# A three-layer graph kernel on one core: an own place for rows of odd steps, another order of turns at layer 0's end, and another way to layer 1's Y

## The chip, the cores and the metric

One core of one Trainium2 chip runs the whole program. The metric is the device time of one execution in microseconds (us). Before the change it is 10283.37 us, the median of 3 runs (10282.08 to 10284.79).

## The reference

A graph of 12,500 nodes with 64 features has 412,500 edges, sorted by destination, each with one of 65 types.

```python
h = relu(layernorm(x))
h = h * clip(out_deg, 1) ** -0.5                      # layer 0
x = x + segment_sum(h[src], dst) * clip(in_deg, 1) ** -0.5
h = relu(layernorm(x))
for l in range(2):                                    # layers 1 and 2 of the kernel
    agg = segment_sum(h[src], dst * 65 + type)        # a mean per destination and type
    conv = relu(einsum("nrd,rdk->nk", agg / max(cnt, 1), W[l]) + h @ root[l] + bias[l])
    h = conv + relu(h @ res_W[l] + res_b[l])
return x + h
```

## The kernel before, in words

Nodes lie in 99 blocks of 128. A *step* is a piece of 33 x 128 edges of the sorted list that reaches into two neighbouring blocks; layers 1 and 2 have 98 steps. A step has three groups (j = 0, 1, 2) of 11 tiles of 128 edges. For a tile, POOL issues one indirect DMA (a *gather*) that fetches 128 rows of 64 floats by index, VectorE builds a one-hot matrix that says which node each edge goes to, and TensorE multiplies the two into PSUM sums. ScalarE copies the step's 33 index columns for POOL (`stage`, L999) and the finished sums to SBUF (`read_sums`, L1004); TensorE turns those into a block (`turn_block`, L1341).

**Layer 0** gathers rows of `h0_table`, but only for 42 of the steps (Q = 42: steps 0 to 41). The other 56 blocks are *counted*: TensorE makes a histogram of sources with one-hot matmuls (L1391), ScalarE and VectorE copy it to SBUF (L1048, L1835), and TensorE multiplies it with all node rows (L1399, `apply_part`). The work is laid out in *turns*. Each turn counts one block; a *gathering turn* also takes in one step's three groups (L1364). A *lone turn* has no gathered step. The order of turns is a tuple of ones (gathering) and zeros (lone): `BODY` = (1,0,1,1,1,0,1,1) runs six times in a loop after one first turn, and `LEAVING` follows with seven turns, five of them gathering. All engines go through the same order. In each turn ScalarE first reads the sums of the step before and stages the indices of step s + 1, then does this turn's copies.

The rows of layer 0 have one place, `rows`, with room for three groups (`ROOM[0]` = J = 3). So POOL's `gather_group` (L885 and on) waits for two counts: `idx_staged`, that the group's indices are there, and `agg_done`, that TensorE has summed the group that lay in the place before, three groups back. The one-hots of layer 0 have one place too. Layers 1 and 2 have a second place for odd steps in `w_raw`, so POOL may run two steps ahead there.

**Y.** Once a block's h is known, TensorE multiplies it with 67 matrices of 64 x 64 (65 types, root, residual): 4288 columns in 9 chunks of up to 512. ScalarE copies each chunk to `ystage`, which has two slots of three chunks, and SyncE saves a slot to `y_table` by DMA. The next layer's gathers fetch rows of that table, so the next layer's first gather waits until every save has landed (`all y saved`). In layer 0 a chunk is one f32 matmul of 64 rows; neighbouring chunks use the upper and the lower half of the array (`whole_chunk`, L1313) with weights `w_raw` kept whole in both halves. In layer 1 h and the weights are split into bf16 parts (VectorE: `split_h` per block, `split_w` once, five operations over 4288 columns) and a chunk is three bf16 matmuls added up (`transform_chunk`, L1292).

**Around the joints.** Layer 1's weights lie in `w1_table`; in the last turn of layer 0 SyncE loads them into `w_scr` in two DMAs (`load_weights_row_by_row`, L620) ahead of that turn's saves of Y; VectorE splits them after the last norm, and TensorE waits for the split (`w_ready`) before layer 1. In layers 1 and 2 one tile per step (two in layer 2) isn't gathered by POOL but fetched row by row by DMAs that SyncE and ScalarE issue (`load_rows`, L323).

## Time and profile before

| | us |
|---|---|
| median of 3 runs | 10283.37 |
| the profiled execution's own time | 10278.55 |
| span of its trace | 10276.7 |
| POOL busy | 7548.9 (73%) |
| VectorE busy | 5355.0 (52%) |
| TensorE matmuls busy | 4477.1 (44%) |
| ScalarE busy | 2249.7 (22%) |
| gathers, POOL's share of the chain that ended last | 64%, and 24% issue |

The trace is of one execution, in us from the first instruction. A busy share is a mean over stages with different limits, so it is read stage by stage: up to 458.61 us the tables are prepared, layer 0 gathers from 458.61 to 2316.89 us, layer 1 from 2367.31 to 6331.86 us, layer 2 from 6362.22 us to nearly the end. What a gather waits for is read from POOL's timeline: each row has the idle time before it in brackets and what ended it; "issue" means that nothing in the profile held it.

### The profile page before, as it was taken

The page shows a single profiled execution, that of the slowest core. Times are in us where ns is not written, and L with a number is a line of the kernel's source. Part 1 is how long each engine was busy: PE and PEld are TensorE (multiplying, and loading weights), DVE is VectorE, ACT ScalarE, POOL GpSimd, SP SyncE. Part 2 cuts the span into 40 slices and gives each one's busy share as a digit, 9 for nine tenths or more (in the row PEclk, how much of TensorE's full clock was granted, in tenths as well). Part 3 has the DMA queues.
Part 4 walks back from the last instruction along what each step waited for, and adds up shares of the span by engine and source line. Part 5 has one row for each costly group of instructions (what it writes and reads, how often), then busy time and mean ns, then how long its engine had stood idle before and what let it go on. Part 6 is the DMA issues. An engine that isn't in the chain of part 4 may idle for free.

```text
span 10276.7 us, 178961 instructions
## 1 busy us (share of the span) xinstructions
PE 4477.1 (44%) x38502; PEld 3253.0 (32%) x38601; DVE 5355.0 (52%) x19831; ACT 2249.7 (22%) x5858; POOL 7548.9 (73%) x8087
## 2 busy tenths in 40 slices
PE   4488888884444444444444443222222222222222
PEld 3366666662222222222222222222222222222222
DVE  9866666666667767767767765222222222222222
ACT  7855555551111111111111111000000000000000
POOL 6667777766777777777777776777777777777777
PEclk8899999996666666666666666555555555555555
DMA  3244444445444444444444443111111111111112
GB/s 89 63 139 149 147 147 147 148 136 171 146 149 143 145 149 143 145 148 139 149 148 141 147 148 120 30 29 29 29 29 29 29 29 29 29 29 29 29 29 41
DMA packets 534216, 1014.18 MB, mean 99 GB/s; under 512 B 242660, under 2 KB 289268, under 8 KB 532964
## 3 DMA queue, kind: packets, MB, share of 16 engines
q1 hardware_dynamic: 256500, 746.14, 20.0%
q0 software_dynamic: 251296, 259.66, 13.1%
q10 hardware_dynamic: 25872, 2.47, 0.3%
q8 instruction: 172, 2.82, 0.1%
q14 instruction: 376, 3.08, 0.1%
HBM read 557.66 MB, written 454.36 MB: 98 GB/s over the span
## 4 chain that ended last, share of the span: by engine, by line
POOL 64%; issue 24%; PE 5%; DVE 5%; ACT 1%; DMA 1%; POOLq 0%; DVEq 0%; SPq 0%; ACTq 0%
POOL rows L895 35%; POOL w_raw L895 28%; DVE ystage L1643 2%; PE block_ps L1399 1%; PE y_ps L1313 1%; ACT scr L1048 1%; PE y_ps L1391 1%; DVE onehot L1678 1%; PE sums_ps L1364 1%; DVE w_parts L1826 0%; DVE w_room L1826 0%; PE signs_ps L1313 0%; DMA rows<-h_table,idx_st 0%; DMA y_table<-ystage 0%; POOLq L496 0%
## 5 line engine op out<-in xcount | busy, mean ns | idle before, releaser
L895 POOL DMA_INDIRECT rows<-y_table,idx_st x3136 | 2961.6, 944 | 1036.6 <-issue 1036.6
L895 POOL DMA_INDIRECT w_raw<-y_table,idx_st x3163 | 2986.7, 944 | 964.9 <-issue 964.9
L1749 DVE TENSOR_SCALAR rr<-rr 128x64 f32<-128x64 f32 x198 | 41.3, 209 | 4073.5 <-PE block_ps L1341 4073.5
L1510 PE MATMUL sums_ps<-onehot,rows 128*64 128x64 f32 x6468 | 755.2, 313 | 2632.6 <-DMA rows<-y_table,idx_st 2557.9
L1510 PE MATMUL sums_ps<-w_raw 128*64 128x64 f32 x6424 | 751.4, 314 | 2542.0 <-DMA w_raw<-y_table,idx_st 2505.4
L895 POOL DMA_INDIRECT rows<-h_table,idx_st x1386 | 1323.9, 955 | 554.2 <-issue 435.3
L1510 PEld LDWEIGHTS sums_ps<-onehot,rows 128*64 128x64 f32 x6468 | 702.7, 222 | 2712.5 <-DMA rows<-y_table,idx_st 1607.7
L1510 PEld LDWEIGHTS sums_ps<-w_raw 128*64 128x64 f32 x6424 | 704.9, 224 | 2615.7 <-issue 2094.1
L999 ACT ACTIVATE idx_st<-edges 128x11 int32 (+1 forms) x714 | 140.7, 211 | 5545.0 <-PE sums_ps L1510 3061.9
L1688 DVE TENSOR_SCALAR_CACHE_REDUCE w_parts<-edges,step_key 128x384 bf16<-128x384 f32 x1568 | 850.7, 605 | 15.6 <-DVE step_key L1668 15.6
L1292 PE MATMUL y_ps<-scr,hT 128*128 128x512 bf16 (+1 forms) x2574 | 728.3, 428 | 111.7 <-ACT hT L1009 93.7
L1680 DVE TENSOR_SCALAR w_raw<-iota,step_rel,step_val 128x64 f32<-128x64 bf16 x3234 | 758.4, 338 | 12.3
L1680 DVE TENSOR_SCALAR onehot<-iota,step_rel,step_val 128x64 f32<-128x64 bf16 x3234 | 753.9, 336 | 19.5 <-PE sums_ps L1331 7.3
L1038 ACT ACTIVATE ystage<-y_ps 128x512 f32<-128x512 f32 (+1 forms) x891 | 505.2, 567 | 379.9 <-PE y_ps L1292 341.3
L1399 PEld LDWEIGHTS block_ps<-edges,scr 128*128 128x128 bf16 x5544 | 468.6, 139 | 165.2 <-issue 158.4
L1399 PE MATMUL block_ps<-edges,scr 128*128 128x192 bf16 x5544 | 515.3, 250 | 0.0
L1292 PEld LDWEIGHTS y_ps<-scr,hT 128*128 128x128 bf16 x2673 | 260.1, 114 | 554.3 <-issue 255.0
L1048 ACT ACTIVATE scr<-y_ps 128x396 bf16<-128x396 f32 x896 | 400.1, 500 | 152.8 <-PE y_ps L1391 141.0
L1688 DVE TENSOR_SCALAR_CACHE_REDUCE w_parts<-w_parts,step_key 128x384 bf16<-128x384 f32 x784 | 425.2, 607 | 0.0
L1024 ACT ACTIVATE ystage<-y_ps 128x512 f32<-128x512 f32 (+1 forms) x495 | 252.2, 542 | 549.3 <-PE y_ps L1313 406.8
L1835 DVE CAST scr<-deg_ps 128x396 bf16<-128x396 f32 x448 | 254.7, 569 | 211.6 <-PE deg_ps L1391 202.2
L1313 PE MATMUL y_ps<-w_raw,hT 64*128 64x512 f32 (+1 forms) x990 | 337.8, 622 | 20.2 <-ACT scr L1048 16.6
(238 smaller groups left out, 7495.9 us busy)
## 6 DMA issues: line engine op xcount, KB each, us to landing
y_table<-ystage SPq DMA_DIRECT2D x396, 768.0 KB
edges<-key_row SPq DMA_DIRECT2D x198, 832.0 KB
rows<-y_table SPq DMA_DIRECT2D x9408, 0.2 KB
y_table<-ystage SPq DMA_DIRECT2D x198, 608.0 KB
w_raw<-y_table ACTq DMA_DIRECT2D x6272, 0.2 KB
w_parts<-key_row SPq DMA_DIRECT2D x99, 832.0 KB
w_raw<-y_table,idx_st POOLq DMA_INDIRECT x3163
rows<-y_table,idx_st POOLq DMA_INDIRECT x3136, 2.5
```

The lines of the kernel that those rows point to most:

```text
L895: pool.indirect_dma_start(out=rows_of(l, u)[:, j, k, 0:D], out_offset=None, in_=table, in_offset=bass.IndirectOffsetOnAxis(ap=idx_of(l, u, ...
L1024: nc.scalar.activation(ystage[:, n % 2, o:o + y_cols(c)], y_banks[(at + c) % 4][:, 0:y_cols(c)], ACT.Copy).then_inc(y_read[0], 1)
L1038: nc.scalar.activation(ystage[:, n % 2, o:o + y_cols(c)], y_ps[c % 2][:, 0:y_cols(c)], ACT.Copy).then_inc(y_read[l], 1)
L1048: nc.scalar.activation(counts_at(half, f), hist_ps[f % 2][half][:, 0:FC * NBK], ACT.Copy)\
L1292: ins = nc.tensor.matmul(y_ps[c % 2][:, 0:n], hT[:, v, a // 2, :], parts_of[l][:, a, c * BANK:c * BANK + n], start=a == 0, stop=a == 2 and ...
L1313: ins = nc.tensor.matmul(bank[:, 0:n], hT_whole[v][half:half + D, :], w_raw[half:half + D, c * BANK:c * BANK + n], start=True, stop=not lastc)
L1399: ins = nc.tensor.matmul(block_ps[:, 0:3 * D], counts.rearrange("p (n h) -> p h n", h=NBK)[:, b, :], h_cols[:, b, :], start=b == 0, stop=b ...
L1510: ins = nc.tensor.matmul(sums_ps[u][0:width, c:c + W], rows_of(l, u)[:, j, k, 0:width], onehot_of(l, u)[:, j, k, :], start=False, stop=False)
L1643: ins = V.tensor_tensor(hist_oh[:, v, 0:k, c0:c1].rearrange("p k (n b) -> p k n b", b=2), iota_ps[:, 0:2 * n].rearrange("p (n b) -> p n b" ...
L1680: ins = V.tensor_scalar(to, iota[:, 0:W], step_rel[:, s_par[0], at], step_val[:, s_par[0], at], ALU.is_equal, ALU.mult)
L1688: ins = V.tensor_scalar(at, key_b[j][:, k * P:(k + 3) * P], step_key[:, s_par[0], j * K + k:j * K + k + 1], None, ALU.is_equal, ALU.add, a ...
L1835: V.tensor_copy(counts_at(half, 2 * k + e), hist_ps[e][half][:, 0:FC * NBK])\
```

## The change

Four edits go together.

1. **Own place.** Group 0 of odd steps of layer 0 gets rows in `w_scr` (`odd_rows`). Since group 0 thus alternates between two places, `gather_group` no longer waits for `agg_done` there. POOL fills the new place with ones beforehand (the 65th column counts edges), after the slots that lay there are saved.
2. **Turns apart.** `LEAVING` was (1,0,0,1,1,1,1) and becomes (1,0,1,1,0,1,1), on all engines.
3. **Layer 1's Y.** `transform1` and `emit_y1` take the place of `transform` and `emit_y`: nine f32 chunks in halves of the array over four PSUM banks, as in layer 0. VectorE writes h once (one operation in place of five) and splits nothing. In the last step all of a block's Y is done right behind group 0, and ScalarE reads the last sums behind the last part of Y.
4. **Weights.** The two weight loads leave the last turn of layer 0. They go to `scr`, on SyncE, after the first `agg_done` of layer 1 and the first row indices, ahead of the row loads; `split_w` at that place is gone, and TensorE waits for the loads themselves.

```diff
+        odd_rows = w_scr[:, YW:YW + K * (D + 1)].rearrange("p (k d) -> p k d", k=K)
+        def group_rows(l, u, j):
+            if l == 0 and u == 1 and j == 0:
+                return odd_rows
+            return rows_of(l, u)[:, j, :, :]
...
-        LEAVING = turns_from(0, 1 + BODIES * BG, 1 + BODIES * BH, (1,) + (0,) * ALONE + (1,) * (LAST - 1), 0)
+        leaving = []
+        for k in range(LAST):
+            between = max(LAST - 1, 1)
+            leaving += [1] + [0] * (-(-ALONE * (k + 1) // between) + (-ALONE * k // between) if k < between else 0)
+        LEAVING = turns_from(0, 1 + BODIES * BG, 1 + BODIES * BH, tuple(leaving), 0)
...
                 def last_turn(now):
                     sp.wait_ge(hist_put, NH * FILLS)
-                    load_weights_row_by_row()
                     save_y(0, now.n - 1, 1 - now.y, at=now.m + Q)
...
                     if l == 1:
-                        sp.wait_ge(w_ready[1], 1)
                         load_keys(J - 1, J - 1)
                     wait_alone(sp, agg_done[l], 1)
                     load_row_idx(sp, 0, 0, 0)
+                    if l == 1:
+                        load_whole_weights()
                     wait_alone(sp, row_placed[0], loads)
                     load_rows(sp, mybir.EngineType.SP, l, 0, 0, 2 * per_step)
...
+            for v in range(2):
+                pool.wait_ge(slots_saved[v], (GROUPS + 1 - v) // 2 * 16)
+            pool.memset(odd_rows, 1.0).then_inc(rows_centred, 1)
             pool.memset(flat(rows), 1.0).then_inc(rows_centred, 1)
...
                         wait_alone(pool, idx_staged[l], q + 1)
-                        wait_alone(pool, agg_done[l], q + 1)
+                        if l or j:
+                            wait_alone(pool, agg_done[l], q + 1)
...
+            def transform1(s, u, parts=range(YG)):
+                if 0 in parts:
+                    turn_whole_h(s, turned_late, 1)
+                    pe.wait_ge(hT_ready[1], s + 1)
+                for c in [c for g in parts for c in range(g * SG, min(g * SG + SG, YC))]:
+                    whole_chunk(s, c, 0, YC * u, 1)
...
-                        pe.wait_ge(w_ready[l], 1)
+                        pe.wait_ge(w_loaded[1], 16 * 2)
...
                             if j == 0:
                                 turn_block(l, s, u)
+                                if l < 2 and last:
+                                    transform1(s, u)
                             if ends:
-                                if l < 2:
-                                    transform(l, s, Y_AFTER[j - 1][1:])
                                 turn_block(l, S, 0)
...
+                if l == 1 and not stored:
+                    dve.wait_ge(hT_done[1], s + 1)
+                    V.scalar_tensor_tensor(h_twice.rearrange("p (a d) -> p a d", a=2),
+                                           agg[:, :].unsqueeze(1).to_broadcast([P, 2, D]), 0.0,
+                                           rr[:, par, D:2 * D].unsqueeze(1).to_broadcast([P, 2, D]), ALU.max, ALU.add)\
+                     .then_inc(h_ready[1], 1)
+                    return
...
-                split_w(1, w_scr[:, 0:YW], 2)
```

**POOL, layer 0's loop over two steps** (`idx_staged0` and `agg_done0` are the two counts; `h_table` the table of layer 0). Before, the odd step:

```order
L495 ISA
L895 DMA rows<-h_table,idx_st 128x64 [waits idx_staged0,agg_done0]
L895 DMA rows<-h_table,idx_st 128x64 x10
L495 REGISTER_ALU
L895 DMA rows<-h_table,idx_st 128x64 [waits idx_staged0,agg_done0]
L895 DMA rows<-h_table,idx_st 128x64 x10
L495 REGISTER_ALU
L895 DMA rows<-h_table,idx_st 128x64 [waits idx_staged0,agg_done0]
L895 DMA rows<-h_table,idx_st 128x64 x10
```

Now; `w_parts` is the tile in which `odd_rows` lie:

```order
L507 ISA
L911 DMA w_parts<-h_table,idx_st 128x64 [waits idx_staged0]
L911 DMA w_parts<-h_table,idx_st 128x64 x10
L507 REGISTER_ALU
L911 DMA rows<-h_table,idx_st 128x64 [waits idx_staged0,agg_done0]
L911 DMA rows<-h_table,idx_st 128x64 x10
L507 REGISTER_ALU
L911 DMA rows<-h_table,idx_st 128x64 [waits idx_staged0,agg_done0]
L911 DMA rows<-h_table,idx_st 128x64 x10
```

The first group goes to another tile and waits for its indices alone (so does the even step's first group); groups 1 and 2 wait as before.

**SyncE, the turns after the loop of layer 0.** A load of slots (`slot_table`) opens each turn, then Y is saved, three DMAs per block: six in a gathering turn, three in a lone one. Before:

```order
L579 DMA same_more<-slot_table 128x128 [waits padded]
L591 DMA y_table<-ystage 128x1536 [waits y_read0] x2
L591 DMA y_table<-ystage 128x1216 [waits y_read0]
L591 DMA y_table<-ystage 128x1536 [waits y_read0] x2
L591 DMA y_table<-ystage 128x1216 [waits y_read0]
L579 DMA same_more<-slot_table 128x128 [waits padded]
L591 DMA y_table<-ystage 128x1536 [waits y_read0] x2
L591 DMA y_table<-ystage 128x1216 [waits y_read0]
L579 DMA same_more<-slot_table 128x128 [waits padded]
L591 DMA y_table<-ystage 128x1536 [waits y_read0] x2
L591 DMA y_table<-ystage 128x1216 [waits y_read0]
L579 DMA same_more<-slot_table 128x128 [waits padded]
```

Now:

```order
L591 DMA same_more<-slot_table 128x128 [waits padded]
L603 DMA y_table<-ystage 128x1536 [waits y_read0] x2
L603 DMA y_table<-ystage 128x1216 [waits y_read0]
L603 DMA y_table<-ystage 128x1536 [waits y_read0] x2
L603 DMA y_table<-ystage 128x1216 [waits y_read0]
L591 DMA same_more<-slot_table 128x128 [waits padded]
L603 DMA y_table<-ystage 128x1536 [waits y_read0] x2
L603 DMA y_table<-ystage 128x1216 [waits y_read0]
L591 DMA same_more<-slot_table 128x128 [waits padded]
L603 DMA y_table<-ystage 128x1536 [waits y_read0] x2
L603 DMA y_table<-ystage 128x1216 [waits y_read0]
L603 DMA y_table<-ystage 128x1536 [waits y_read0] x2
```

Behind the first gathering turn stood two lone ones; now the second lone one has moved behind two gathering turns.

**TensorE, the last step of layer 1** (`w_raw` holds the rows and one-hots of the odd step, `h_parts` h, L1341 and L1380 are `turn_block`). Before, from its first product of a block to its second:

```order
L1341 MATMUL block_ps<-ident,agg_t 128x64 [waits block_read1,sums_read1]
L1341 MATMUL block_ps<-ident,agg_t 128x64
L1510 MATMUL sums_ps<-w_raw 64x64 [waits gathered111,onehot_ready1]
L1510 MATMUL sums_ps<-w_raw 64x64 x10
L1280 MATMUL t_ps<-ident_b,h_parts 128x128 [waits h_ready1]
L1280 MATMUL t_ps<-ident_b,h_parts 128x128
L1292 MATMUL y_ps<-scr,hT 128x512 [waits y_read1,hT_ready1]
L1292 MATMUL y_ps<-scr,hT 128x512 x2
```

Now:

```order
L1380 MATMUL block_ps<-ident,agg_t 128x64 [waits block_read1,sums_read1]
L1380 MATMUL block_ps<-ident,agg_t 128x64
L1332 MATMUL t_ps<-ident,h_parts 128x128 [waits h_ready1]
L1344 MATMUL y_ps<-scr,hT 128x512 [waits y_read1,hT_ready1]
L1344 MATMUL signs_ps<-scr,hT 128x512 [waits y_read1]
L1344 MATMUL deg_ps<-scr,hT 128x512 [waits y_read1]
L1344 MATMUL y_ps<-scr,hT 128x512 [waits y_read1] x2
L1344 MATMUL signs_ps<-scr,hT 128x512 [waits y_read1]
```

The matmuls of Y (L1292, now L1344) stood behind the sums of group 1 (`gathered111`); they stand ahead of them now, and the sums follow 7 rows on.

## Rows read from the trace of the kernel before

**Rows 1.** Layers 1, 2: windows with length, busy us (count) per engine, clock, DMA

```profile
4000.00:4250.00 250.00, 105.68 (x637) 69.71 (x642) 174.52 (x694) 41.53 (x92) 189.01 (x201) 0.64 0.46 145
8000.00:8250.00 250.00, 59.42 (x456) 52.92 (x456) 51.94 (x234) 7.81 (x31) 188.91 (x201) 0.51 0.15 29
```

**Rows 2.** POOL's timeline, gathers after waits: start, us, what [idle before <-ender]

```profile
458.61 1.04 POOL L895 DMA_INDIRECT rows<-h_table,idx_st  x1 [19.85 <-issue]
...
738.69 0.94 POOL L895 DMA_INDIRECT rows<-h_table,idx_st  x1 [6.67 <-PE sums_ps L1364]
...
2036.39 0.94 POOL L895 DMA_INDIRECT rows<-h_table,idx_st  x1 [6.19 <-PE sums_ps L1364]
...
2193.35 0.94 POOL L895 DMA_INDIRECT rows<-h_table,idx_st  x1 [33.48 <-PE sums_ps L1364]
...
2367.31 0.94 POOL L895 DMA_INDIRECT rows<-y_table,idx_st  x1 [50.42 <-issue]
...
6362.22 0.94 POOL L895 DMA_INDIRECT rows<-y_table,idx_st  x1 [30.36 <-issue]
```

**Rows 3.** Layer 0: windows, between two POOL waits, then from turn to turn

```profile
738.69:862.12 123.43, 111.50 (x1178) 77.25 (x1175) 82.54 (x279) 71.31 (x175) 93.56 (x99) 0.92 0.45 149
1154.60:1186.28 31.68, 30.67 (x346) 21.42 (x346) 23.94 (x86) 20.65 (x53) 24.06 (x26) 1.00 0.49 165
1186.28:1252.74 66.46, 54.43 (x598) 38.11 (x598) 40.53 (x128) 36.31 (x90) 49.71 (x53) 0.87 0.40 132
1025.26:1059.46 34.20, 30.65 (x345) 21.38 (x345) 23.94 (x85) 20.42 (x53) 25.94 (x28) 1.00 0.52 176
1059.46:1123.03 63.57, 56.01 (x601) 40.14 (x598) 40.85 (x128) 36.79 (x90) 47.73 (x51) 0.84 0.40 128
2290.53:2341.31 50.78, 34.72 (x328) 24.75 (x326) 7.70 (x26) 20.26 (x49) 19.96 (x22) 0.80 0.63 195
```

**Rows 4.** TensorE's timeline, layer 0: waits for gathered rows

```profile
1069.02 0.66 PE L1364 MATMUL sums_ps<-onehot,rows 128*65 128x64 f32 x8 [2.14 <-DMA rows<-h_table,idx_st]
...
1198.39 1.11 PE L1364 MATMUL sums_ps<-onehot,rows 128*65 128x64 f32 x8 [6.41 <-DMA rows<-h_table,idx_st]
...
2263.42 1.11 PE L1364 MATMUL sums_ps<-onehot,rows 128*65 128x64 f32 x8 [5.37 <-DMA rows<-h_table,idx_st]
...
2304.78 1.11 PE L1364 MATMUL sums_ps<-onehot,rows 128*65 128x64 f32 x8 [8.12 <-DMA rows<-h_table,idx_st]
```

**Rows 5.** ScalarE's timeline, layer 0: indices staged; a wait at its end

```profile
731.93 0.41 ACT L999 ACTIVATE idx_st<-edges 128x11 int32 x3
...
2325.65 0.60 ACT L1024 ACTIVATE ystage<-signs_ps 128x512 f32<-128x512 f32 x1 [8.87 <-DMA y_table<-ystage]
```

**Rows 6.** SyncE's timeline, last turn: the loads of layer 1's weights

```profile
2309.97 1.15 SPq L620 DMA_DIRECT2D w_parts<-w_table  x2
```

**Rows 7.** Layer 0: windows before and after TensorE's 6.41 us wait

```profile
1125.00:1192.00 67.00, 64.75 (x753) 45.09 (x753) 50.37 (x181) 44.77 (x115) 48.24 (x51) 1.00 0.47 160
1198.00:1206.00 8.00, 7.09 (x83) 5.30 (x83) 4.05 (x15) 4.63 (x13) 5.87 (x8) 0.70 0.13 27
```

**Rows 8.** TensorE's timeline, layer 0: four Y matmuls at either clock

```profile
1106.64 2.08 PE L1313 MATMUL y_ps<-w_raw,hT 64*128 64x512 f32 x4 [0.19 <-ACT scr L1048]
...
1133.19 1.13 PE L1313 MATMUL y_ps<-w_raw,hT 64*128 64x512 f32 x4 [0.27 <-ACT scr L1048]
```

**Rows 9.** TensorE's timeline as layer 1 begins

```profile
2402.28 0.47 PE L1510 MATMUL sums_ps<-onehot,rows 128*64 128x64 f32 x2 [18.07 <-DMA rows<-y_table]
```

**Rows 10.** VectorE's and TensorE's timeline as layer 1 ends

```profile
6335.40 2.54 DVE L1680 TENSOR_SCALAR w_raw<-iota,step_rel,step_val 128x64 f32<-128x64 bf16 x11
...
6343.90 0.66 PE L1341 MATMUL block_ps<-ident,agg_t 64*128 64x64 f32 x4 [0.95 <-ACT agg_t L1004]
...
6346.10 0.22 DVE L1704 TENSOR_TENSOR h_parts<-h_rest,h_parts 128x64 bf16<-128x64 f32 x1
...
6353.36 4.05 PE L1292 MATMUL y_ps<-scr,hT 128*128 128x512 bf16 x12 [2.08 <-ACT ystage L1038]
```

More of the change, by code:

```diff
@@ L486, in gnn_kernel @@
         FIRST = turns_from(0, 0, 0, (1,), BODY[0] if BODIES else 1)[0]
-        LEAVING = turns_from(0, 1 + BODIES * BG, 1 + BODIES * BH, (1,) + (0,) * ALONE + (1,) * (LAST - 1), 0)
+        leaving = []
+        for k in range(LAST):
+            between = max(LAST - 1, 1)
+            leaving += [1] + [0] * (-(-ALONE * (k + 1) // between) + (-ALONE * k // between) if k < between else 0)
+        assert sum(leaving) == LAST and len(leaving) == LAST + ALONE
+        LEAVING = turns_from(0, 1 + BODIES * BG, 1 + BODIES * BH, tuple(leaving), 0)
         def spread_root_at(n):
@@ L615, in _, with load_whole_weights @@
                 save_weights(1)
-                def load_weights_row_by_row():
+                def load_whole_weights():
                     sp.wait_ge(w1_saved, 48)
                     for half in (0, D):
-                        sp.dma_start(w_scr[half:half + D, 0:YW], w1_table).then_inc(w_loaded[1], 16)
+                        sp.dma_start(scr[half:half + D, 0:YW], w1_table).then_inc(w_loaded[1], 16)
                 def last_turn(now):
                     sp.wait_ge(hist_put, NH * FILLS)
-                    load_weights_row_by_row()
                     save_y(0, now.n - 1, 1 - now.y, at=now.m + Q)
@@ L1010, in copy_hT, with copy_whole_hT, emit_y1 @@
                   .then_inc(hT_ready[l], 1)
-            def copy_whole_hT(s, v, turned):
-                act.wait_ge(hT_done[0], s + 1 + 1)
-                nc.scalar.activation(hT_whole[v], turned, ACT.Relu).then_inc(hT_ready[0], 1)
+            def copy_whole_hT(s, v, turned, l=0):
+                act.wait_ge(hT_done[l], s + 1 + 1)
+                nc.scalar.activation(hT_whole[v], turned, ACT.Relu).then_inc(hT_ready[l], 1)
+            def emit_y1(s, u, i, parts=range(YG)):
+                for g in parts:
+                    if g == 0:
+                        copy_whole_hT(s, 0, turned_late, 1)
+                    n = YG * u + g
+                    act.wait_ge(y_saved[1][n % 2], (i * YG + n // 2 + 1) * 16)
+                    for c in range(g * SG, min(g * SG + SG, YC)):
+                        act.wait_ge(y_done[1], s * YC + c + 1)
+                        o = (c - g * SG) * BANK
+                        nc.scalar.activation(ystage[:, n % 2, o:o + y_cols(c)],
+                                             y_banks[(YC * u + c) % 4][:, 0:y_cols(c)], ACT.Copy).then_inc(y_read[1], 1)
             def emit_whole_y(s, u, i, at):
@@ L1299, in transform_chunk, with turn_whole_h, whole_chunk @@
                 ins.then_inc(y_done[l], 1)
-            def turn_whole_h(s, turned):
-                pe.wait_ge(h_ready[0], s + 1 + 1)
-                nc.tensor.transpose(turned, h_twice, ident[:, :]).then_inc(hT_done[0], 1)
-            def whole_chunk(s, c, v, at):
+            def turn_whole_h(s, turned, l=0):
+                pe.wait_ge(h_ready[l], s + 1 + 1)
+                nc.tensor.transpose(turned, h_twice, ident[:, :]).then_inc(hT_done[l], 1)
+            def whole_chunk(s, c, v, at, l=0):
                 if at + c >= 4:
-                    pe.wait_ge(y_read[0], s * YC + c - 2)
+                    pe.wait_ge(y_read[l], s * YC + c - 2)
+                elif l == 1 and c == 0:
+                    pe.wait_ge(y_read[1], s * YC + 1)
+                w_whole = w_raw if l == 0 else scr
                 lastc = c == YC - 1
@@ L1313, in whole_chunk @@
                 ins = nc.tensor.matmul(bank[:, 0:n], hT_whole[v][half:half + D, :],
-                                       w_raw[half:half + D, c * BANK:c * BANK + n], start=True, stop=not lastc)
+                                       w_whole[half:half + D, c * BANK:c * BANK + n], start=True, stop=not lastc)
                 if lastc:
@@ L1363, in add_tiles @@
                         c = column_of(j * K + k, T, LEFT)
-                        ins = nc.tensor.matmul(sums_ps[u][0:D + 1, c:c + W], rows_of(0, u)[:, j, k, 0:D + 1],
+                        ins = nc.tensor.matmul(sums_ps[u][0:D + 1, c:c + W], group_rows(0, u, j)[:, k, 0:D + 1],
                                                onehot_of(0, u)[:, j, k, :], start=False, stop=False)
@@ L1500, in sum_step @@
                             ends = last and j == J - 1
-                            if l < 2 and j and not ends:
-                                transform(l, s, Y_AFTER[j - 1][1:])
+                            if l < 2 and j and not last:
+                                transform1(s, u, Y_AFTER[j - 1][1:])
                             pe.wait_ge(onehot_ready[l], q + 1)
@@ L1516, in sum_step @@
                                 turn_block(l, s, u)
+                                if l < 2 and last:
+                                    transform1(s, u)
                             if ends:
-                                if l < 2:
-                                    transform(l, s, Y_AFTER[j - 1][1:])
                                 turn_block(l, S, 0)
-                            if l < 2:
-                                transform(l, s, Y_AFTER[j][0:1])
+                            if l < 2 and not last:
+                                transform1(s, u, Y_AFTER[j][0:1])
                     with pe.Fori(0, S // 2 - 1) as i:
@@ L1705, in split_h, with split_w @@
                  .then_inc(h_ready[l], 1)
-            def split_w(l, of=w_raw[:, :], loads=6):
-                dve.wait_ge(w_loaded[l], 16 * loads)
-                to = parts_of[l]
+            def split_w(l):
+                dve.wait_ge(w_loaded[l], 16 * 6)
+                to, of = parts_of[l], w_raw[:, :]
                 step(V.tensor_copy(to[:, 0, :], of))
@@ L1931, in _ @@
                         s_half[0] = i
-                        step.enter(i, {1: 2 * (7 + 2 * J), 2: 2 * 4}[l])
+                        step.enter(i, {1: 2 * (3 + 2 * J), 2: 2 * 4}[l])
                         for u in range(2):
```

15 lines of the change are left out of this document (8 added, 7 removed).

## The prediction

> **What bounds the kernel now.** I read the windows first, since each layer has another limit. The two windows in [rows 1] lie in layers 1 and 2: 201 gathers per 250 us in both, POOL busy 189 of 250, so a gather costs 1.244 us and a step of layer 1 (33 gathers less the one fetched row by row, 32) about 40 us. VectorE is busy 174.5 us in one window and 51.9 in the other, TensorE 105.7 and 59.4, and the number of gathers is the same: POOL alone paces both layers. So layer 1's shorter work for TensorE and VectorE can only pay at the joints, and layer 0 has to be read turn by turn.
>
> In layer 0 POOL's timeline shows which gathers had to wait [rows 2]. From 738.69 to 2036.39 there are eleven waits of 6 to 7 us, of which the first and the last stand there. Each ends with a sum of TensorE (`sums_ps`, the older group in the one place of `rows`), at group 0 of every third step; then come 33.48 us at the loop's end, 50.42 at the joint to layer 1, and 30.36 at the joint to layer 2. The eleven lie (2036.39 - 738.69) / 10 = 129.77 us apart. The 99 gathers between two waits need 123.43 [rows 3]: a period is POOL's 123.43 and a wait of 6.3.
>
> That wait is one half of a ring. TensorE's turns [rows 3] say so: a plain gathering turn takes 31.68 us with TensorE busy 30.67; a gathering turn and a lone one together take 66.46, and in it TensorE waits 6.41 us for the rows [rows 4] that POOL had begun late. In the other half of the loop (the window of 63.57) the wait is 2.14 us, and its neighbour turn takes 34.20 since the loop turns over there. Six of the eleven periods are of the first kind, A (66.46 + 2 x 31.68 = 129.8), five of the second, B (63.57 + 34.20 + 31.68 = 129.5). In a period of kind A the two engines wait for each other in turn; in B TensorE is nearly always busy.
>
> **The change part by part.** The sum is made against the profiled execution's 10278.55 us; the median is 4.8 above it, which I add at the end.
>
> *Own place.* POOL's wait at group 0 goes away. What is late next is the index copy: the three groups of indices of the waiting step were staged by 731.93 + 0.41 = 732.34 [rows 5], and the gather before the wait had ended at 738.69 - 6.67 = 732.02, so 0.3 us of the 6.67 stay. The rows then lie ready 6.4 us earlier. In A that takes TensorE's 6.41 and the period falls from 129.8 to 123.4, which is POOL's own floor, 123.43; I take 124, since group 1 still waits for `agg_done`: 5.8 x 6 = 35. In B TensorE gives back 2.14 and a little of the slow clock behind its wait, and then binds itself: 127, 2.8 x 5 = 14. Together 49. Bounds: if half of TensorE's waits comes back in another place, 3.2 x 6 + 1.1 x 5 = 25; if every period falls to the floor, 11 x 6.34 = 70. I stay in the middle, since TensorE's own windows give these two lengths separately.
>
> The fill with ones and the two counts of slots before the first gather cost nothing: the first gather stands behind 19.85 us in which POOL has no work that the profile shows [rows 2], and the fill is one operation in them. Without that cover the price would be at most the 19.85 again.
>
> *Turns apart and weights out of the last turn.* With two lone turns in a row POOL runs out of places; five gathering ones follow in which TensorE waits for rows, 5.37 and 8.12 us at two of them [rows 4]. In the very last turn ScalarE waits 8.87 us for a slot of `ystage` [rows 5], whose save is queued at SyncE behind the two loads of the weights, issued at 2309.97 [rows 6]. That last turn takes 50.78 us at a granted clock of 0.80 against 31.68 for a plain one at 1.00 [rows 3]: 19.1 us too long, which the 8.12, the 8.87 and the longer busy time (34.72 against 30.67) account for. With the 5.37 of the turn before and some 2 for its clock this makes 26.5; I take 25, since a wait of 1 or 2 us will stay at the new lone turn. Bounds: 11 (the loads' part and a little), 30 (nothing stays, and the wait of 33.48 at POOL gives a few us more).
>
> *Layer 1's end.* Block 98's product starts at 6343.90 behind ScalarE's read of the sums, and that read stood behind Y of block 97, whose matmuls stood behind sums of group 1. Now Y of 97 is done before, and what is late next is the one-hot of the last group, which ends at 6335.40 + 2.54 = 6337.94 [rows 10]. With a product at 6338.5 that is 5.4 us. After it, four chunks of three bf16 matmuls took 4.05 us (with a wait of 2.08 before them) [rows 10], so nine take 9.1; four f32 ones take 1.13 or 2.08 [rows 8], so ScalarE's 0.60 per copy [rows 5] paces them: 5.4. Of that difference of 3.7 to 5.8 I take 4.5: 10 in all; bounds 5 and 13. It is read from the wait of 30.36 at the next joint, which should be about 20.
>
> *What I cost at nothing.* The splits gone from VectorE and the f32 Y in layer 1 lie beside POOL, which never stops there; TensorE has 144 of 250 us to spare [rows 1]. The weights now stand at SyncE ahead of the row loads: 2 x 64 x 4288 x 4 bytes at the 195 GB/s of the last window in [rows 3] are 11.3 us. TensorE's first sums of layer 1 waited until 2402.28 for those row loads [rows 9]. But POOL has two steps' places, 65 gathers or 81 us from 2367.31, that is until 2448: 46 us in which a later start reaches nobody. The price is 0, or 11.3 if the cover fails.
>
> The Trainium skill (DMA: Bandwidth & Descriptors, "Queues, rings and completion order") says that on each SDMA engine descriptors are consumed in ring order; so by it the whole 2.2 MB go before the row loads of the same queue, against the change. By that rule the sum would lose the 11.3 only if the 46 us were used up. The order in which 8.87 us followed the loads in the last turn agrees with it.
>
> The sum: 49 + 25 + 10 = 84, 10278.55 - 84 = 10194.6, and with 4.8 added 10199. With all lower bounds, 25 + 11 + 5 = 41, it is 10242; with all upper ones, 70 + 30 + 13 = 113, 10170.
>
> **The rivals.** *POOL paces every period.* TensorE's waits in B go further than I think, as its clock there (0.84 in the window with the wait) comes up to 1.00; then all periods are at 123.43: 70 + 25 + 10 = 105, 10178. For it: busy 56.01 in that window holds slow matmuls. Against: the 2.5 us at the loop's turn belong to no wait for rows.
>
> *The turns stay as they are.* Group 1, still in one place, waits as group 0 did, and no period gets shorter: 25 + 10 = 35, 10248. For it: groups 1 and 2 wait for the same count of TensorE's. Against: the wait is only at the first group behind a lone turn, and 11 gathers, 13.7 us, follow before group 1 is due, more than twice the 6.4.
>
> *VectorE held up POOL.* If VectorE's operations keep POOL from its descriptors, four fewer per step, 0.22 each [rows 10], give 0.88 x 98 = 86 more: 10113. Against: 201 gathers per 250 us beside 174.5 us of VectorE and beside 51.9 alike. The Trainium skill (SBUF — State Buffer, "SBUF: two separate sides") describes this as a trap: while VectorE runs an operation in a mode with two ports, GpSimd cannot write the descriptors. The two windows do not agree that it matters here.
>
> *Slower: the granted clock falls in the turns of layer 0.* A turn has 18 chunks for Y, nine rows of four, and a row takes 2.08 us at the lower level and 1.13 at the higher [rows 8]: 8.6 us a turn. If a turn's new shape left TensorE at 1.2 GHz, 41 turns would cost 353, less the 84: 10552. It decides from 84 / 8.6 = 10 turns on. Against: the clock was granted at 1.00 while TensorE was busy 64.75 of 67 us, and fell to 0.70 only behind a wait [rows 7]; the change takes waits away. The Trainium skill (TensorE: Matmul & The Clock Gate, "The HAM clock gate") has it that activity releases the throttle, and the rows agree.
>
> *Nothing changes* (10283): the place is used, but an index copy is late by as much as the sum was. Against: [rows 5].
>
> **How the numbers follow.** Forecast 10199: 0.56. POOL at every period: 0.19. Turns as they are: 0.15. VectorE held POOL: 0.02. No change: 0.04. Slower: 0.04. The first two hold 0.75, so the range reaches the third: 10165 to 10250, which also takes in all the bounds of the unknown costs. Less than 0.2%, 20.6 us, is what a measurement of this kernel cannot tell from no change. Faster by more than that: 0.56 + 0.19 + 0.15 + 0.02 = 0.92; within it 0.04; slower 0.04.
>
> **What would show it.** Right: in place of eleven waits of 6 to 7 us, POOL's timeline has gathers into the other tile (`w_parts`) that wait under 1 us, and periods alternate between about 124 and 127; the 33.48 is gone; layer 1's first gather comes 74 us earlier, near 2293; no wait of ScalarE behind the weights; the joint to layer 2 is 20 us in place of 30, and the stretch between the joints as long as before. Wrong: a wait of 5 us or more at group 1 of the same steps (the turns stay), a TensorE turn of 31.7 us that has become 35 or more (the clock), or POOL waits within layer 1 (the row loads or Y became late).

## The result, and the profile after

The changed kernel takes 10189.69 us (median of 4 runs, 10186.36 to 10190.97) against 10282.73 us before (median of 4 runs, one more than in the table ahead of the prediction): ratio 0.9909, 95% interval 0.9892 to 0.9926, or 93 us less. The forecast was 10199, in the range 10165 to 10250. The profiled span falls from 10276.7 to 10184.6 us, by 92.1, and that difference can be followed by landmarks. The next rows are POOL's timeline of the changed kernel, with the columns of [rows 2].

```profile
458.28 1.05 POOL L911 DMA_INDIRECT rows<-h_table,idx_st  x1 [19.10 <-DMA h_table<-scr]
...
602.77 0.94 POOL L911 DMA_INDIRECT w_parts<-h_table,idx_st  x1 [7.54 <-ACT idx_st L1015]
...
726.73 0.94 POOL L911 DMA_INDIRECT rows<-h_table,idx_st  x1 [0.30 <-issue]
...
851.93 0.94 POOL L911 DMA_INDIRECT w_parts<-h_table,idx_st  x1 [1.64 <-ACT idx_st L1015]
...
1970.89 0.95 POOL L911 DMA_INDIRECT rows<-h_table,idx_st  x1 [0.30 <-issue]
...
2095.48 0.94 POOL L911 DMA_INDIRECT w_parts<-h_table,idx_st  x1 [1.05 <-ACT idx_st L1015]
...
2187.19 0.94 POOL L911 DMA_INDIRECT w_parts<-h_table,idx_st  x1 [9.32 <-ACT idx_st L1015]
...
2279.67 0.94 POOL L911 DMA_INDIRECT rows<-y_table,idx_st  x1 [51.44 <-issue]
...
6268.55 0.94 POOL L911 DMA_INDIRECT rows<-y_table,idx_st  x1 [21.98 <-issue]
```

Steps 6 and 36 stood at 738.69 and 2036.39 before; they stand at 726.73 and 1970.89 now, 12.0 and 65.5 us earlier, and wait only the 0.30 us that lie between any two gathers. The waits that are left in the loop, four of 1.5 to 1.7 us between these two steps, end with an index copy of ScalarE, not with a sum of TensorE. Layer 1 begins 87.6 us earlier (2367.31 to 2279.67), layer 2 93.7 us earlier (6362.22 to 6268.55). So the first 65.5 us are won by step 36 of layer 0, the next 22.1 at its end, and 6.0 in layer 1; layer 2 and what follows give 1.6 back.

TensorE's waits over the same ten periods (steps 6 to 36) say what went; first the kernel before, then the changed one. The columns are the time in all, the number of waits, and the longest.

```profile
PE sums_ps L1364 <- DMA rows<-h_table,idx_st: 45.5, 10, 6.5
```

```profile
PE y_ps L1430 <- ACT scr L1076: 43.9, 88, 0.8
PE y_ps L1430 <- issue: 10.8, 5, 2.7
...
PE sums_ps L1403 <- DMA rows<-h_table,idx_st: 3.6, 5, 1.0
```

The same ten periods as windows, before and after, show the rest. The columns, as in [rows 1], are the length, the busy time (and count) of TensorE's matmuls, its weight loads, VectorE, ScalarE and POOL, then the granted clock, the DMA share and GB/s.

```profile
738.69:2036.39 1297.70, 1162.72 (x12875) 815.67 (x12872) 883.68 (x2971) 771.79 (x1921) 936.10 (x991) 0.93 0.44 148
726.73:1970.89 1244.16, 1149.97 (x12868) 804.37 (x12866) 883.14 (x2968) 771.07 (x1921) 937.30 (x991) 0.95 0.46 154
```

Of the 53.5 us that the ten periods lost, 41.9 are waits for rows, and 12.7 are matmuls that took less time, at a granted clock of 0.95 in place of 0.93; TensorE's other waits grew by 1.1. Two single periods, of either half of the loop, with the same columns: before, and after the change, where a third row stands for the window of layer 1 in [rows 1].

```profile
869.24:998.99 129.75, 115.51 (x1292) 80.68 (x1289) 88.37 (x298) 76.96 (x193) 93.66 (x100) 0.93 0.44 147
998.99:1128.32 129.33, 117.12 (x1291) 82.90 (x1288) 88.45 (x298) 77.26 (x193) 93.57 (x100) 0.92 0.45 148
```

```profile
851.93:975.95 124.02, 115.37 (x1297) 80.28 (x1297) 89.02 (x299) 78.10 (x195) 93.85 (x100) 0.96 0.46 156
975.95:1101.15 125.20, 115.66 (x1283) 80.87 (x1283) 87.36 (x295) 76.02 (x191) 93.67 (x100) 0.93 0.46 152
4000.00:4250.00 250.00, 107.29 (x584) 75.72 (x584) 167.19 (x664) 35.92 (x89) 189.01 (x201) 0.58 0.48 149
```

Kind A (the wait of 6.4) lost 5.7 us with TensorE's busy time nearly unchanged; kind B lost 4.1, of which 1.5 are busy time (117.12 to 115.66). Layer 1 still makes 201 gathers in 250 us.

### The profile page after: what moved, and what is told of

Read it like the earlier page. It is cut to its first block, busy times and chain, and to the rows that moved or that the text cites. A ratio compares the mean times of both kernels' runs of the same rounds, so it can differ in the third digit from the quotient of the medians.

```text
span 10184.6 us, 176149 instructions
## 1 busy us (share of the span) xinstructions
PE 4431.9 (44%) x37611; PEld 3308.0 (32%) x37611; DVE 5253.2 (52%) x19430; ACT 2177.0 (21%) x5858; POOL 7555.1 (74%) x8088
## 4 chain that ended last, share of the span: by engine, by line
POOL 59%; issue 23%; PE 10%; DVE 4%; ACT 2%; DMA 1%; POOLq 0%; DVEq 0%; SPq 0%; ACTq 0%
POOL rows L911 31%; POOL w_raw L911 28%; PE block_ps L1438 3%; PE y_ps L1344 2%; DVE ystage L1682 2%; ACT scr L1076 2%; PE signs_ps L1344 1%; PE y_ps L1430 1%; PE sums_ps L1403 1%; DVE onehot L1717 0%; PE deg_ps L1344 0%; DMA y_table<-ystage 0%; DVE w_parts L1872 0%; POOL w_parts L911 0%; PE y_ps L1348 0%
## 5 line engine op out<-in xcount | busy, mean ns | idle before, releaser
L911 POOL DMA_INDIRECT rows<-h_table,idx_st x1155 | 1107.1, 958 | 370.7 <-issue 344.9
L1344 PE MATMUL y_ps<-scr,hT 64*128 64x512 f32 (+1 forms) x990 | 526.6, 824 | 47.2 <-ACT hT L1030 47.2
L1052 ACT ACTIVATE ystage<-y_ps 128x512 f32<-128x512 f32 (+1 forms) x495 | 252.4, 543 | 545.1 <-PE y_ps L1344 403.1
L1003 ACT ACTIVATE ystage<-iota,w_parts 128x128 bf16<-128x128 bf16 x1176 | 343.7, 390 | 3.0 <-PE signs_ps L1292 2.8
L1682 DVE TENSOR_TENSOR ystage<-t_ps,edges 128x896 bf16<-128x896 bf16 x588 | 343.9, 658 | 0.7 <-DVE win_cnt L1672 0.4
L1344 PE MATMUL y_ps<-w_raw,hT 64*128 64x512 f32 (+1 forms) x990 | 335.3, 618 | 18.4 <-ACT scr L1076 13.1
L1344 PE MATMUL signs_ps<-scr,hT 64*128 64x512 f32 x396 | 333.3, 936 | 0.0
```

The costliest lines, as they stand in the source:

```text
L911: pool.indirect_dma_start(out=group_rows(l, u, j)[:, k, 0:D], out_offset=None, in_=table, in_offset=bass.IndirectOffsetOnAxis(ap=idx_of(l, ...
L1003: ins = nc.scalar.activation(hist_oh[:, v, K - SIGNS + a, 0:P], iota[:, 0:P], ACT.Sign, bias=lo_half[:, bass.ds(q * SIGNS + a, 1)], scale= ...
L1052: nc.scalar.activation(ystage[:, n % 2, o:o + y_cols(c)], y_banks[(at + c) % 4][:, 0:y_cols(c)], ACT.Copy).then_inc(y_read[0], 1)
L1344: ins = nc.tensor.matmul(bank[:, 0:n], hT_whole[v][half:half + D, :], w_whole[half:half + D, c * BANK:c * BANK + n], start=True, stop=not ...
L1682: ins = V.tensor_tensor(hist_oh[:, v, 0:k, c0:c1].rearrange("p k (n b) -> p k n b", b=2), iota_ps[:, 0:2 * n].rearrange("p (n b) -> p n b" ...
```

## Experiments

Each experiment ran beside the kernel before, which took 10281.13 us (experiments 1 to 4), 10277.18 (6 to 9) or 10277.03 (5 and 10). So the times below are given as differences to it, and the changed kernel's own is -93.0. The landmarks come from one profiled execution of each kernel.

**1. The first edit alone (`own_only`).** The kernel before with the second place and without the wait:

```diff
-                        wait_alone(pool, agg_done[l], q + 1)
+                        if l or j:
+                            wait_alone(pool, agg_done[l], q + 1)
...
+            pool.memset(odd_rows, 1.0).then_inc(rows_centred, 1)
...
```

> The kernel before with the first edit alone (own place for group 0 of odd steps, fill and counts). Theory A, the own place opens the ring of POOL and TensorE by itself: POOL's step 36 starts 60 to 66 us earlier as in the changed kernel (65.5 there), and since the end of layer 0 keeps its two lone turns in a row and its weight loads, the total falls by about the same, 65 us, to 10217. Theory B, group 0 is only one of the three groups in the ring, and the gain needs the other order of turns: waits of some 6 us reappear at groups 1 or 2 or at the loop's turn, and less than 35 us is won (10248 or more).

10208.83 us against 10281.13, ratio 0.9929 (0.9912 to 0.9946), -72.3. POOL's timeline:

```profile
1973.66 0.95 POOL L906 DMA_INDIRECT rows<-h_table,idx_st  x1 [0.30 <-issue]
...
2126.26 0.94 POOL L906 DMA_INDIRECT w_parts<-h_table,idx_st  x1 [29.18 <-ACT idx_st L1010]
...
2300.43 0.94 POOL L906 DMA_INDIRECT rows<-y_table,idx_st  x1 [50.68 <-issue]
```

Step 36 (the first row) starts 62.7 us earlier than before, and layer 1 66.9. The wait at step 39, behind the two lone turns, stays (29.2 us in place of 33.5). Theory A holds: the loop's gain needs no other edit.

**2. The second edit alone (`turns_only`).** In short:

```diff
-        LEAVING = turns_from(..., (1,) + (0,) * ALONE + (1,) * (LAST - 1), 0)
+        LEAVING = turns_from(..., tuple(leaving), 0)       # 1, 0, 1, 1, 0, 1, 1
```

> The kernel before with the second edit alone (the seven turns after the loop as 1,0,1,1,0,1,1). Theory A, the edits add up: the waits of 5.37 and 8.12 us at the end and their slow clock go, while the 8.87 us behind the weight loads stay: about 16 us faster, 10267. Theory B, without the own place POOL waits behind each of the two lone turns instead of once for long: two waits of 6 to 20 us in place of 33.48, and no gain (within 6 us of before).

10265.73 against 10281.13, ratio 0.9986 (0.9976 to 0.9996), -15.4. POOL's timeline:

```profile
2258.34 0.94 POOL L900 DMA_INDIRECT rows<-h_table,idx_st  x1 [9.33 <-PE sums_ps L1369]
...
2352.95 0.94 POOL L900 DMA_INDIRECT rows<-y_table,idx_st  x1 [53.62 <-issue]
```

Waits of 6.6 us (step 39) and 9.33 (step 41) take the place of 33.48, as theory B says of POOL, but layer 1 begins 14.4 us earlier, as theory A says: the time is A's.

**3. The third and fourth edits alone (`y_only`).** The diff is the changed kernel's, without `odd_rows` and `LEAVING`.

> The kernel before with the third and fourth edits alone (layer 1's Y in f32 and halves, weights loaded as layer 1 begins). Theory A: 9 us at layer 0's end (ScalarE no longer waits 8.87 behind the weight loads), and 6 to 10 us at layer 1's end (the joint to layer 2 falls from 30.4 to about 21): 10266. Theory B, VectorE's splits held POOL up in layer 1: the stretch of gathers in layer 1 (3964.5 us before) is shorter by up to 86 us, total 10185. Theory C: the weight loads stand in the way of the row loads and the gathers of layer 1 wait: slower than 10270.

10266.04 against 10281.13, ratio 0.9985 (0.9976 to 0.9995), -15.1. POOL's timeline:

```profile
2366.87 0.94 POOL L895 DMA_INDIRECT rows<-y_table,idx_st  x1 [43.74 <-issue]
...
6353.55 0.94 POOL L895 DMA_INDIRECT rows<-y_table,idx_st  x1 [21.75 <-issue]
```

This execution was 6.2 us late at step 41 (3.1 of it at the first gather) and 0.4 early at layer 1's first gather: 6.7 at layer 0's end. The joint to layer 2 shrinks by 8.6. Theory A. The three parts alone give 72 + 15 + 15 = 103 where all together give 93; with intervals of some 17, 10 and 10 us these two can't be told apart. By landmarks at layer 1's first gather (66.9, 14.4 and 6.7 against 87.6) the parts add up.

**4. Filling TensorE's wait, in the wrong place (`filler`).** The kernel before with zeros added to the sums, in the loop's gathering turns behind a lone one:

```diff
                             clear_sums(u, D + 1)
+                            for _n in range(fill):
+                                clear_sums(u, D + 1, start=False)
                         pe.wait_ge(onehot_ready[0], s * J + j + 1)
...
-                            pe_turn(now)
+                            pe_turn(now, fill=44 if lone and now.gathers else 0)
+                            lone = not now.gathers
```

> The kernel before, with 44 matmuls of zeros (bf16, 256 columns, added to the sums) on TensorE in each of the 12 gathering turns of the loop that stand behind a lone turn, just ahead of its wait for the rows of group 0; they do nothing but fill the wait of 6.4 or 2.1 us. Theory A, the slow clock after the wait is part of the ring: with TensorE busy the granted clock behind the wait stays near 1.00 where it was 0.70, and POOL's eleven periods of 129.8 us fall by 1 to 2.5 us where the filler fits into the wait: 6 to 25 us faster in all. Theory B, the wait itself is the whole cost: periods stay at 129.8 us (kinds with the 6.4 us wait), and grow by up to 3 us where the wait was 2.1 us and the filler is longer; no change or up to 15 us slower.

10346.49 against 10281.13, ratio 1.0065 (1.0049 to 1.0082): 65 us slower, which neither theory had. POOL's first and last wait of the eleven, then TensorE's timeline:

```profile
748.99 0.94 POOL L895 DMA_INDIRECT rows<-h_table,idx_st  x1 [10.95 <-PE sums_ps L1366]
...
2101.11 0.94 POOL L895 DMA_INDIRECT rows<-h_table,idx_st  x1 [10.81 <-PE sums_ps L1366]
```

```profile
1222.89 1.11 PE L1366 MATMUL sums_ps<-onehot,rows 128*65 128x64 f32 x8 [6.48 <-DMA rows<-h_table,idx_st]
```

I had put the filler where TensorE doesn't wait: it waits in the turn ahead of a lone one, and for group 1. What the miss shows is the ring itself. The filler delays the sum of group 0 behind the lone turn, the one that POOL's wait ends with; POOL's wait rises from 6.3 to between 10.5 and 13, TensorE still waits 6.48, and a period takes on average (2101.11 - 748.99) / 10 = 135.2 us, 5.4 more. The filler itself takes some 5 us. Over twelve turns 5.4 make 65. The wait that TensorE has elsewhere in the ring absorbs none of it.

**5. Filling it in the right place (`filler2`).** The same zeros before group 1, in the body's fifth turn:

```diff
+                        for _n in range(fill if j == 1 else 0):
+                            clear_sums(u, D + 1, start=False)
                         pe.wait_ge(onehot_ready[0], s * J + j + 1)
...
-                        for now in body_turns(i):
-                            pe_turn(now)
+                        for n_turn, now in enumerate(body_turns(i)):
+                            pe_turn(now, fill=44 if n_turn == 4 else 0)
```

> The kernel before, with the same 44 matmuls of zeros, but where TensorE does wait: once per loop body, in the gathering turn of the 6.4 us wait (the fifth turn of the body, ahead of a lone one), just ahead of its wait for the rows of group 1. They take some 5 us and fit into the wait. Theory A, the slow clock behind the wait is a cost of its own: the granted clock stays near 1.00 behind it, the six periods with the 6.4 us wait get shorter by 1 to 2.5 us, 6 to 15 us in all, and that is where the forecast of the loop fell short. Theory B, in those periods the wait is the whole cost (TensorE's busy time per period is 115.5 us there before and 115.4 after the change): periods stay at 129.7 us within 0.5, and the time at that of before within 5 us.

10273.22 against 10277.03, ratio 0.9997 (0.9987 to 1.0006). TensorE's timeline, then the window around the wait, first of the kernel before:

```profile
1190.94 4.97 PE L1331 MATMUL sums_ps<-zeros_b 128*65 128x256 bf16 x44
...
1197.70 0.66 PE L1366 MATMUL sums_ps<-onehot,rows 128*65 128x64 f32 x8 [1.79 <-DMA rows<-h_table,idx_st]
```

```profile
1190.00:1206.00 16.00, 8.90 (x114) 6.48 (x114) 6.46 (x24) 7.57 (x22) 12.04 (x14) 0.79 0.15 29
1190.00:1206.00 16.00, 13.73 (x157) 11.05 (x158) 7.08 (x25) 7.99 (x22) 12.21 (x13) 0.89 0.13 28
```

The wait shrinks to 1.79 and the clock of the window is higher, 0.89 for 0.79, with four tiles in 0.66 us in place of 1.11; yet steps 6 to 36 move by no more than 1.5 us. Periods of kind A are 0.5 us shorter on average, those of kind B 0.4 longer. Theory B: in kind A the slow clock behind the wait costs next to nothing, the wait is nearly all.

**6. The weight loads back in the last turn (`loads_late`).** The changed kernel with:

```diff
                     sp.wait_ge(hist_put, NH * FILLS)
+                    sp.wait_ge(w1_saved, 48)
+                    for half in (0, D):
+                        sp.dma_start(w_scr[half:half + D, 0:YW], w1_table).then_inc(w_loaded[1], 16)
...
```

> The changed kernel, with the two loads of layer 1's weights put back where they stood before, in the last turn of layer 0 ahead of its saves of Y, into the old place, as well as in the new place (their result is not used; TensorE waits for all four loads). Theory A, the loads in the last turn delay the saves of Y and by them ScalarE and the joint: 6 to 9 us slower than the changed kernel, about 10197, with layer 1's first gather at 2286 to 2289 in place of 2279.7. Theory B, the gain of that part came from the new order of turns alone: no change, 10190.

10191.54 against 10277.18, ratio 0.9916 (0.9899 to 0.9932), -85.6: 7.4 slower than the changed kernel, which the intervals alone can't tell from no change. ScalarE's wait for a save, in the changed kernel and here:

```profile
2252.38 0.60 ACT L1052 ACTIVATE ystage<-deg_ps 128x512 f32<-128x512 f32 x1 [5.32 <-DMA y_table<-ystage]
```

```profile
2247.44 0.60 ACT L1056 ACTIVATE ystage<-signs_ps 128x512 f32<-128x512 f32 x1 [6.68 <-DMA y_table<-ystage]
...
2261.41 0.60 ACT L1056 ACTIVATE ystage<-deg_ps 128x512 f32<-128x512 f32 x1 [3.16 <-DMA y_table<-ystage]
```

Layer 1's first gather stands at 2289.23, 9.6 us later, 2.7 of which it was already late at step 41. By this landmark the loads cost 6.9 us, theory A. But the changed kernel too waits 5.32 us for a save there, and 2.98 and 1.59 behind it: the saves of the last blocks hold ScalarE without the loads.

**7. Indices one turn earlier (`stage_early`).** In ScalarE's program (`behind` says that the turn before gathered):

```diff
+                    elif behind and (not isinstance(now.s, int) or now.s + 1 < Q):
+                        act.wait_ge(agg_done[0], now.s * J + ROOM[0])
+                        for j in range(J):
+                            stage(0, now.s + 1, 1 - now.u, j)
...
```

> The changed kernel, with ScalarE's copies of a step's indices moved up by one turn where a lone turn lies between (they are made at the start of the lone turn, once the sums of the step two back are done). Theory A, POOL now sets the pace of layer 0 and its last waits are for these copies (7.54 us at step 3, 1.65 once per loop body, 9.32 at step 41): the waits go, a loop body falls from 249.1 to 247.5 us, and layer 1's first gather comes 8 to 16 us earlier: 10174 to 10182. Theory B, TensorE sets the pace and POOL's waits are only its slack: the waits at steps 3 to 39 go, rows lie waiting for TensorE, and the time stays at 10190 within 4 us.

10182.08 against 10277.18, ratio 0.9907 (0.9890 to 0.9923), -95.1. POOL's timeline:

```profile
597.37 0.94 POOL L911 DMA_INDIRECT w_parts<-h_table,idx_st  x1 [0.30 <-issue]
...
878.49 0.95 POOL L911 DMA_INDIRECT rows<-h_table,idx_st  x1 [1.00 <-PE sums_ps L1378]
...
2175.92 0.95 POOL L911 DMA_INDIRECT w_parts<-h_table,idx_st  x1 [0.30 <-issue]
...
2196.25 0.94 POOL L911 DMA_INDIRECT rows<-h_table,idx_st  x1 [6.82 <-PE sums_ps L1411]
...
2279.06 0.94 POOL L911 DMA_INDIRECT rows<-y_table,idx_st  x1 [53.79 <-issue]
```

Step 3 starts 5.4 us earlier and step 41 11.3, but step 37 only 1.5, and layer 1's first gather 0.6. The waits come back at groups 1 and 2, where the older rows are still held. In the loop two periods take 248.6 us on average in place of 248.8, where theory A had 1.6 less. Theory B: these waits of POOL's were slack, in the loop nearly all of it; the end of layer 0 is set by TensorE.

**8. More work for VectorE in layer 1 (`dve_copies`).**

```diff
                      .then_inc(h_ready[1], 1)
+                    for k in range(8):
+                        V.tensor_copy(scr[:, YW + 200 * (k + 1):YW + 200 * (k + 2)], scr[:, YW:YW + 200])
```

> The changed kernel, with eight copies on VectorE more per step of layer 1 (f32, 128 x 200, from SBUF to SBUF; nothing reads them), about 0.2 us each, 98 x 8 x 0.2 = 157 us in all. Theory A, POOL alone paces layer 1 and VectorE has room: the number of gathers per 250 us stays 201 and the time stays at 10190 within 10 us. Theory B, the trap that the Trainium skill describes (SBUF - State Buffer, "SBUF: two separate sides": an f32 copy of this kind locks GpSimd out while it writes descriptors): gathers get longer or further apart, and a part of the 157 us shows in the time: 40 us slower or more.

10187.31 against 10277.18, ratio 0.9914 (0.9897 to 0.9931), -89.9. The copies and the window:

```profile
L1798 DVE COPY scr<-scr 128x200 f32<-128x200 f32 x56 | 12.1, 286 | 0.0
```

```profile
4000.00:4250.00 250.00, 102.80 (x584) 74.88 (x584) 178.92 (x720) 35.51 (x89) 189.01 (x201) 0.60 0.46 147
```

201 gathers, 189.01 us busy, and the span of layer 1 is the changed kernel's within 1 us. Theory A; the trap doesn't show with these copies.

**9. The weights eight times (`weights8`).**

```diff
+                        for _n in range(8):
+                            if _n:
+                                sp.wait_ge(w_loaded[1], 32 * _n)
                             load_whole_weights()
...
```

> The changed kernel, with the two loads of the whole weights made eight times, one pair after the other, ahead of the row loads; the first pair took 12.4 us to land. Theory A, the 0 of the forecast is slack of 46 us: seven pairs more delay TensorE's first sums of layer 1 by 90 to 105 us, POOL runs out of places about 81 us after its first gather and waits 45 to 65 us there, once, and the total rises by as much. Theory B, the loads ahead of the row loads have no slack to use: POOL waits about 95 us and the total rises by 95. Theory C, TensorE makes it up by running faster than POOL: no change.

10238.96 against 10277.18, ratio 0.9960 (0.9945 to 0.9975), -38.2: 55 us slower than the changed kernel. SyncE's timeline, in the changed kernel and then here, and POOL's only long wait in layer 1:

```profile
2280.81 1.23 SPq L632 DMA_DIRECT2D scr<-w_table  x2
2287.10 25.02 SPq L330 DMA_DIRECT2D rows<-y_table  x64
```

```profile
2286.65 103.07 SPq L632 DMA_DIRECT2D scr<-w_table  x16
2391.31 24.77 SPq L330 DMA_DIRECT2D rows<-y_table  x64
```

```profile
2420.42 0.94 POOL L914 DMA_INDIRECT rows<-y_table,idx_st  x1 [54.08 <-ACT idx_st L1018]
```

The row loads begin 105.8 us after the layer's first gather (at 2285.49), where the changed kernel has 7.4 (2287.10 against 2279.67). Of the 98.4 us of delay POOL waits 54.1, so 44.3 were slack. Theory A.

**10. The second lone turn earlier (`lone_early`).** In short:

```diff
-        LEAVING = turns_from(..., tuple(leaving), 0)
+        LEAVING = turns_from(..., (1, 0, 1, 0, 1, 1, 1), 0)
```

> The changed kernel, with the seven turns behind the loop as 1,0,1,0,1,1,1 (the second lone turn one gathering turn earlier). Theory A, TensorE sets the end of layer 0 and the 9.32 us that POOL waits at step 41 are its slack: layer 1's first gather stays at 2279.7 within 4 us, and so does the time at the changed kernel's. Theory B, that wait is on the path: it goes, and layer 1's first gather comes 5 to 9 us earlier. Theory C, with the lone turns closer together three gathering turns follow in which TensorE waits for rows again (5 and 8 us as before the change): 5 to 13 us slower.

10185.02 against 10277.03, ratio 0.9911 (0.9895 to 0.9928), -92.0. POOL's timeline:

```profile
2155.14 0.94 POOL L911 DMA_INDIRECT rows<-h_table,idx_st  x1 [19.43 <-ACT idx_st L1015]
...
2280.13 0.94 POOL L911 DMA_INDIRECT rows<-y_table,idx_st  x1 [42.74 <-issue]
```

POOL waits 19.43 us at step 40 in place of 9.32 at step 41, and layer 1's first gather stays at 2280.13. Theory A: where POOL waits in these turns is its slack.

## Why the prediction was right, and where its sizes were off

That the total came within 10 us owes something to luck: by the landmarks of the result the loop gave 16.5 us more than forecast, and the other terms 8.5 less.

*POOL paces layers 1 and 2.* Right: the window after and experiment 8 keep the 201 gathers; the rival of VectorE falls.

*Own place, 49.* The mechanism was right and experiment 1 shows it alone; the size was not. The gain by step 36 is 65.5. First, the sum left out the wait at step 3, which was this:

```profile
608.46 0.94 POOL L895 DMA_INDIRECT rows<-h_table,idx_st  x1 [13.12 <-PE sums_ps L1364]
```

It falls from 13.12 us to 7.54: 5.4 of the 65.5. Second, the eleven periods from step 3 to step 36 gave 59.8 for 49. A was right (124.02 for 124, and 36 us in six periods for 35); B gave 24 for 14. The step that was mis-sized is "in B TensorE gives back 2.14 and a little of the slow clock behind its wait, and then binds itself: 127": B takes 125.20. Its 4.1 us are the 2.1 of the wait, 0.6 of the gap at the loop's turn, and 1.5 of busy time. By its length B came nearer to the rival in which POOL paces every period, but POOL isn't at its own pace in it: it waits 1.64 us for an index copy at its end, and with that copy out of the way (experiment 7) waits for TensorE's sums take the place of these waits, and A and B together stay within 0.3 us. POOL's floor is 123.7 and not 123.43, since that window ends with its last gather and leaves out the 0.30 us to the next one; the shortest period of the changed kernel is 123.74. What made TensorE's busy time in B shorter wasn't tried; experiment 5, which raised the clock behind the wait, was in A and won next to nothing.

*What is late next.* Right: the index copy, 0.3 forecast for the waiting step, up to 1.7 measured in the loop. The rival that the turns stay, with group 1 waiting, falls.

*Turns apart and weights, 25.* Measured 22.1. The turns alone give 14.4 (16 by the forecast's split), the loads 6.7 to 6.9 for 8.87: the row showed ScalarE's whole wait, and part of it is the saves' own. TensorE, which sets the end, waited less behind it, and in the changed kernel it has no such wait. From TensorE's waits before, with the columns used above, between 2193 and 2367 us:

```profile
PE signs_ps L1313 <- ACT ystage L1024: 5.8, 1, 5.8
```

The three parts that the prediction names for its 19.1 us add up to 21.0 with the 8.87, and to 18.0 with the 5.8. The wait that was to stay at the new lone turn is 9.32 us and not 1 or 2, but it is slack (experiments 7 and 10).

*Layer 1's end, 10.* Measured 8.4 at the joint (30.36 to 21.98); by landmarks layer 1 and this joint together won 6.0. Rows of the changed kernel there, VectorE and then TensorE, answer to [rows 10]:

```profile
6249.27 2.54 DVE L1719 TENSOR_SCALAR w_raw<-iota,step_rel,step_val 128x64 f32<-128x64 bf16 x11
```

```profile
6253.02 0.66 PE L1380 MATMUL block_ps<-ident,agg_t 64*128 64x64 f32 x4 [0.86 <-ACT agg_t L1020]
...
6255.39 2.08 PE L1344 MATMUL y_ps<-scr,hT 64*128 64x512 f32 x4 [0.37 <-ACT hT L1030]
```

The one-hot is late next, as forecast: it ends at 6251.81, and the block's product follows at 6253.02. From the last gather's end (6331.86 before, 6246.57 after) to that product it was 12.04 us and is 6.45: 5.6, with 5.4 forecast. From the product to layer 2's first gather it was 18.32 and is 15.53: 2.8 for 4.5. The prediction took four rows of f32 matmuls for four chunks; they are two, since each f32 chunk shows as two (18 for the nine chunks of the last block, and the prediction itself has nine rows of four for a turn's 18 chunks). So at the lower level of the clock, where the first of these matmuls ran (2.08 us per four), nine chunks need 9.4 us on TensorE and not 5.4 on ScalarE, and ScalarE waited for them; the last of them ran at the higher level.

*Costs of nothing.* The fill: first gather at 458.28 for 458.61. The weights ahead of the row loads: 12.4 us to land (11.3 estimated), hidden, with a slack of 44.3 measured and 46 worked out. The Trainium skill (DMA: Bandwidth & Descriptors, "Queues, rings and completion order") says that descriptors are consumed in ring order on each SDMA engine. No run here tests it: the weights have landed at about 2294 us, and the row loads are being issued until 2312. Layer 1's gathers took 3966.9 us from the first to the end of the last, 2.3 more than before, and layer 2 took 1.6 more. Both lie within what executions differ by: in experiments 3, 6, 7, 8 and 10, whose layers 1 and 2 have the same Y, the two took 3963.7 to 3971.4 and 3913.3 to 3920.4 us, and 3964.5 and 3914.5 before.

*Slower by the clock.* Falls: the granted clock over the ten periods is 0.95, and was 0.93.

## What to carry to other kernels

Where two engines wait for each other in turn, price a new place by the longer of the two engines' own periods, below which the ring can't fall, then look at what else in that period shrinks once the wait is gone; a delay on the ring cost its full length although one of the two engines still shows a wait elsewhere (experiment 4). A wait in a stretch whose end another engine sets is slack: removing or moving it left that end where it was, within 1 us (experiments 7 and 10). Slack that is worked out from the room of a buffer can be measured by repeating the transfer until something waits (experiment 9).

## What the runs showed of the hardware

In a ring with POOL, a wait of TensorE of 6.4 us behind which the granted clock was low (0.79 over the 16 us around it) cost little more than the wait: with the clock at 0.89 the periods that have it fell by 0.5 of 129.9 us, while the others grew by 0.4 (experiment 5). And eight f32 copies per step on VectorE, from SBUF to SBUF, of 0.29 us each, left the gathers that POOL issues as they were (201 in 250 us, 189.01 us busy, with and without them; experiment 8).
